# ViT block with product-key experts: third PSUM bank set for the one-hot rounds, two down products ahead, half-precision picks

## What was changed

1. **Three bank sets.** Round n takes the banks from `ROUND_BANKS[n % 3]`: 0, 6 or 2. Round n waits for product n - 3 instead of n - 2. Round 0 waits for 31 silus, round 1 for none, round 2 for all 32.
2. **PE's order.** Rounds 0 to 2, `opened(0)`, round 3, `opened(1)`, 8 blocks of `experts(0)`, round 4, round 5, 8 blocks, round 6, 8 blocks, round 7, 8 blocks. From tile 2 on the order is the one of before, `opened(j - 1)` standing ahead of the tile's first round for j of 3 and 4. `experts(0)` waits for products 0 to 3; round 4 stands behind its first share and not ahead of it.
3. **Ring of five.** `build_slots` 4 moves ahead of `best_pairs(4)`; behind product 3 stand three builds (5 to 7) and not four, and from product 4 on each product has its build.
4. **`places(4)`** moves from behind product 9 to ahead of the wait for the last silu; `weights` of tile 4 moves from behind product 11 to behind product 9.
5. **Picks in half precision.** `topf` and `self_` are float16; `topf` holds each index twice, so that pairs lie side by side. The comparison and the product cover both sides in one instruction each (512 elements in place of two times 256 in f32); one sum over 8 takes both sides, reading `oneh` with a step of 64 float16. All the numbers are integers up to 127, which float16 holds exactly.

```diff
-RING = 4
-FREE_FROM = EX - 1
+RING = 5
+ROUND_BANKS = (0, 6, 2)
 GATED = 16
 EXP_AT = 18
 SPLITS = 4
+FIRST = TT // ROUND
...
-        topf = sb("topf", [128, 2, FH, TOPK])
+        topf = sb("topf", [128, TOPK, 2 * FH, 2], F16)
...
-        self_ = sb("self_", [128, 2, FH, TOPK])
+        self_ = sb("self_", [128, 2 * FH * TOPK], F16)
         pick = sb("pick", [128, 2, FH, TOPK])
-        oneh = sb("oneh", [128, FH, TOPK, TOPK])
+        oneh = sb("oneh", [128, TOPK, 2 * FH * TOPK], F16)
...
-                chain(nc.vector.tensor_copy(topf[:, :, :, :], topi[:, :, :, :]))
+                chain(nc.vector.tensor_copy(topf[:, :, :, :], topi[:, :, :, :].rearrange("p s h i -> p i (s h)").unsqueeze(3)
+                                            .broadcast_to([128, TOPK, 2 * FH, 2])))
...
-                chain(nc.vector.tensor_copy(self_[:, :, :, :], sel[:, :, :, :]))
-                for p in range(2):
-                    behind()
-                    chain(nc.vector.tensor_tensor(oneh[:, :, :, :],
-                                                  self_[:, p].unsqueeze(3).broadcast_to([128, FH, TOPK, TOPK]),
-                                                  iota8.unsqueeze(1).unsqueeze(1).broadcast_to([128, FH, TOPK, TOPK]),
-                                                  ALU.is_equal))
-                    behind()
-                    chain(nc.vector.tensor_tensor(oneh[:, :, :, :], oneh[:, :, :, :],
-                                                  topf[:, p].unsqueeze(2).broadcast_to([128, FH, TOPK, TOPK]),
-                                                  ALU.mult))
-                    behind()
-                    chain(nc.vector.tensor_reduce(pick[:, p], oneh[:, :, :, :], AX.X, ALU.add))
+                chain(nc.vector.tensor_copy(self_[:, :], sel[:, :, :, :].rearrange("p s h k -> p (s h k)")))
+                behind()
+                chain(nc.vector.tensor_tensor(oneh[:, :, :].rearrange("p i (c t) -> p i c t", t=2),
+                                              by_pairs(self_[:, :]).unsqueeze(1)
+                                              .broadcast_to([128, TOPK, FH * TOPK, 2]),
+                                              iota_rep[:, 0:TOPK, :].unsqueeze(2)
+                                              .broadcast_to([128, TOPK, FH * TOPK, 2]), ALU.is_equal))
+                behind()
+                one = oneh[:, :, :].rearrange("p i (g c t) -> p (i g) c t", g=2 * FH, t=2)
+                chain(nc.vector.tensor_tensor(one, one, topf[:, :, :, :].rearrange("p i g t -> p (i g) t").unsqueeze(2)
+                                              .broadcast_to([128, TOPK * 2 * FH, TOPK // 2, 2]), ALU.mult))
+                behind()
+                chain(nc.vector.tensor_reduce(pick[:, :, :, :].rearrange("p s h k -> p (s h k)"),
+                                              oneh[:, :, :].rearrange("p i c -> p c i"), AX.X, ALU.add))
...
             logits(IC, TILES)
+            places(IC)
...
-                half = ps[:, 2 * (i % 2):2 * (i % 2) + 2, 0:QL * EX * w]
+                bank = ROUND_BANKS[i % 3]
+                half = ps[:, bank:bank + 2, 0:QL * EX * w]
...
-                if i == RING - 1:
-                    for ahead in range(RING, 2 * RING):
+                if i == FIRST - 1:
+                    for ahead in range(RING, FIRST + RING - 1):
                         build_slots(ahead)
-                elif RING < i < len(rounds) - RING + 1:
+                elif FIRST <= i < len(rounds) - RING + 1:
                     build_slots(i + RING - 1)
                 if i == 9:
-                    places(IC)
-                elif i == 11:
                     weights(IC, TILES, 2)
...
-                    pe.wait_ge(sil_ready, EX)
-                    pe.wait_ge(ld_ue, 16 * 4)
                     pe.wait_ge(ld_down, 16)
...
                 if lo == 0:
+                    if j == 0:
+                        pe.wait_ge(ld_ue, 16 * 4)
                     pe.wait_ge(g_ready, n_g)
...
-            for j in range(TILES):
-                n_g, done = n_p, 0
-                n_r = -(-valid(j) // ROUND)
+            def one_hot(n):
+
+                w = rounds[n][2]
+                bank = ROUND_BANKS[n % 3]
+                pe.wait_ge(slots_ready, n + 1)
+                if n == 0:
+                    pe.wait_ge(sil_ready, EX - 1)
+                if n == 2:
+                    pe.wait_ge(sil_ready, EX)
+                if n >= 3:
+                    pe.wait_ge(g_ready, n - 2)
+                for t in range(w):
+                    for a in range(2):
+                        for i in range(Q // QL):
+                            own = slice(QL * SLOTS * i, QL * SLOTS * (i + 1))
+                            last = mm(ps[:, bank + i, QL * EX * t:QL * EX * (t + 1)],
+                                      R[own, n % RING, t // 2, :, t % 2],
+                                      A[own, n % RING, t // 2, QL * a:QL * (a + 1), :, t % 2]
+                                      .rearrange("p q x -> p (q x)"),
+                                      start=(a == 0), stop=(a == 1))
+                last.then_inc(pe_p, 1)
+
+            for n in range(3):
+                one_hot(n)
+            opened(0)
+            one_hot(3)
+            opened(1)
+            share = EX // FIRST
+            experts(0, 0, share, FIRST)
+            one_hot(FIRST)
+            for i in range(1, FIRST):
+                one_hot(FIRST + i)
+                experts(0, share * i, share * (i + 1), FIRST)
+            n_p = 2 * FIRST
+            for j in range(2, TILES):
+                n_g, n_r = n_p, -(-valid(j) // ROUND)
+                if j >= 3:
+                    opened(j - 1)
                 for i in range(n_r):
-                    if j >= 1 and i == 0:
-                        opened(j - 1)
-                    w = min(ROUND, valid(j) - i * ROUND)
-                    pe.wait_ge(slots_ready, n_p + 1)
-                    if n_p < 2:
-                        pe.wait_ge(sil_ready, FREE_FROM + n_p)
-                    if n_p >= 2:
-                        pe.wait_ge(g_ready, n_p - 1)
-                    for t in range(w):
-                        for a in range(2):
-                            for i2 in range(Q // QL):
-                                own = slice(QL * SLOTS * i2, QL * SLOTS * (i2 + 1))
-                                last = mm(ps[:, 2 * (n_p % 2) + i2, QL * EX * t:QL * EX * (t + 1)],
-                                          R[own, n_p % RING, t // 2, :, t % 2],
-                                          A[own, n_p % RING, t // 2, QL * a:QL * (a + 1), :, t % 2]
-                                          .rearrange("p q x -> p (q x)"),
-                                          start=(a == 0), stop=(a == 1))
-                    last.then_inc(pe_p, 1)
+                    one_hot(n_p)
                     n_p += 1
-                    if j >= 1:
-
-                        hi = EX * (i + 1) // n_r
-                        experts(j - 1, done, hi, n_g)
-                        done = hi
+                    experts(j - 1, EX * i // n_r, EX * (i + 1) // n_r, n_g)
             opened(TILES - 1)
             experts(TILES - 1, 0, EX, n_p)
```

2 lines of the change are left out of this document (removed).

## The program it belongs to

```python
h = tok(x)                                 # 16 images of 96x96, 36 patches and a class token: T = 592 rows of D = 256
h = h + attention(layernorm(h))            # 16 heads, rotary, causal
x = layernorm(h)                           # hidden_states of the last layer
q = (x @ w_queries.T).reshape(b, t, 2, 4, 32)
sim = einsum('btphn,hkpn->pbthk', q, keys)            # 128 keys a side
sx, ix = top_k(sim[0], 8); sy, iy = top_k(sim[1], 8)
scores, pos = top_k((sx[..., :, None] + sy[..., None, :]).reshape(b, t, 4, 64), 8)
indices = take_along_axis(ix[..., :, None] * 128 + iy[..., None, :], pos)   # one of 4096 experts
ew = silu(einsum('btd,bthkd->bthk', x, down_embed[indices])) * softmax(scores)
h + silu(x @ w_gate.T) * (x @ w_up.T) @ w_down.T + einsum('bthk,bthkd->btd', ew, up_embed[indices])
```

## Baseline

| | us |
|---|---|
| median of 3 runs | 264.19 |
| the profiled execution's own time | 264.43 |
| its span, first to last instruction | 262.6 |
| PE busy in the span | 234.1 (89%) |
| DVE busy | 174.3 (66%) |
| ACT busy | 64.2 (24%) |
| POOL busy | 55.0 (21%) |

### Its profile

How to read it: one execution, slowest core, us unless ns; L and a number is a source line. 1 busy time by engine, 2 the same in 40 slices (tenths; PEclk the granted TensorE clock), 3 DMA queues, 4 the chain that set the end, 5 groups by cost and what they waited for, 6 DMA issues and landing times.

```text
span 262.6 us, 5557 instructions
## 1 busy us (share of the span) xinstructions
PE 234.1 (89%) x2308; PEld 197.6 (75%) x2308; DVE 174.3 (66%) x470; ACT 64.2 (24%) x118; POOL 55.0 (21%) x71
## 2 busy tenths in 40 slices
PE   0897984889876899999997999799999999999995
PEld 0896653768642599999997999678888888888763
DVE  0938199668886249999999995799659985421000
ACT  3701118334462242423327444300000000000000
POOL 5014147123432522514222530000000000000000
PEclk9999999999995899999999999889999999999999
DMA  7970000140103171152053410300000000000000
GB/s 251 386 233 0 0 1 0 15 150 24 34 20 96 50 238 42 42 200 76 9 168 114 148 51 2 96 0 2 0 22 2 0 22 0 22 0 2 20 0 14
DMA packets 14809, 16.78 MB, mean 64 GB/s; under 512 B 848, under 2 KB 13248, under 8 KB 14784
## 3 DMA queue, kind: packets, MB, share of 16 engines
q1 hardware_dynamic: 13776, 15.44, 18.2%
q10 hardware_dynamic: 1008, 0.99, 1.1%
HBM read 15.22 MB, written 1.21 MB: 63 GB/s over the span
## 4 chain that ended last, share of the span: by engine, by line
PE 60%; DVE 32%; issue 3%; ACT 2%; ACTq 1%; POOL 1%; DVEq 0%
PE ps L1146 27%; PE ps L1106 10%; PE ps L1136 4%; PE ps L891 4%; DVE topi L730 4%; PE ps L1166 4%; PE ps L966 3%; DVE top L727 3%; PE ps L1040 3%; DVE big L581 2%; DVE xn L541 2%; PE ps L916 2%; DVE stats L533 2%; DVE besti L746 1%; DVE oneh L757 1%
## 5 line engine op out<-in xcount | busy, mean ns | idle before, releaser
L1146 PE MATMUL ps<-ue,big 128*128 128x256 f32 (+1 forms) x320 | 73.2, 384 | 0.0
L1146 PEld LDWEIGHTS ps<-ue,big 128*128 128x128 f32 (+1 forms) x320 | 57.0, 182 | 10.8
L1106 PE MATMUL ps<-hn_hi,de_hi 128*128 128x296 f32 x128 | 38.8, 303 | 1.5 <-DVE actT L780 1.5
L1106 PE MATMUL ps<-hn_lo,de_hi 128*128 128x296 f32 x128 | 38.4, 300 | 0.0
L1106 PE MATMUL ps<-hn_hi,de_lo 128*128 128x296 f32 x128 | 38.3, 299 | 0.0
L859 DVE TENSOR_TENSOR big<-ps,big 128x1024 f32<-128x1024 f32 (+1 forms) x19 | 22.7, 1197 | 22.2 <-PE ps L1166 17.0
L506 ACT ACTIVATE big<-ps 128x592 f32<-128x592 f32 x32 | 21.2, 666 | 40.7 <-PE ps L1106 40.7
L1106 PEld LDWEIGHTS ps<-hn_hi,de_hi 128*128 128x128 f32 x128 | 24.1, 188 | 3.4 <-DVE actT L780 1.8
L1106 PEld LDWEIGHTS ps<-hn_hi,de_lo 128*128 128x128 f32 x128 | 24.2, 189 | 0.0
L1106 PEld LDWEIGHTS ps<-hn_lo,de_hi 128*128 128x128 f32 x128 | 24.0, 188 | 0.0
L380 POOL TENSOR_TENSOR de_lo<-de,de_hi 128x512 fp32r<-128x512 f32 x16 | 21.4, 1336 | 1.3
(11 more groups left out here) (131 smaller groups left out, 375.7 us busy)
## 6 DMA issues: line engine op xcount, KB each, us to landing
de<-in_down_t SPq DMA_DIRECT2D x16, 256.0 KB, 2.9
ue<-in_up_e SPq DMA_DIRECT2D x4, 1024.0 KB, 5.6
big<-in_patches SPq DMA_DIRECT2D x6, 296.0 KB, 4.9
big<-in_w_tok ACTq DMA_DIRECT2D x6, 128.0 KB, 5.3
big<-in_w_qkv SPq DMA_DIRECT2D x1, 768.0 KB, 8.4
h_scratch<-big SPq DMA_DIRECT2D x5, 111.0 KB
downT<-in_wdown_t SPq DMA_DIRECT2D x1, 512.0 KB, 8.6
slots<-in_gate_t SPq DMA_DIRECT2D x1, 512.0 KB, 3.7
```

The source lines that it names most:

```text
L1106: last = mm(ps[:, dense_bank(e) + a, 0:HALF], half[:, (e // 2) % SPLITS, k, own], src[:, k, a * HALF:(a + 1) * HALF], start=(n == 0), stop ...
L1146: last = mm(acc, sil[:, e, j * 128:j * 128 + Q * v], ue[:, e, :], start=False, stop=(e == EX - 1))
```

## Expected

PE bounds the kernel, full but for holes ahead of block 18 (1.53 us) and at the rounds, where its clock fell. Terms 1.53 + 2.24 + 1.23 = 5.00 us gave 259.2, with slightly late DVE 259.3 us; range 258.8 to 261.0.

## Measured

The edit saved 1.4% of the run time.

| | before | after |
|---|---|---|
| median of 4 runs each, on one chip, us | 264.23 (264.04 to 264.32) | 260.13 (259.86 to 262.01) |
| ratio after to before | | 0.9861 (0.9813 to 0.9908) |
| the profiled execution's own time | 264.43 | 259.86 |
| its span | 262.6 | 258.1 |
| first `best_keys` (MAX8) starts | 95.04 | 94.19 |

The account below looks back on a forecast made before the run.

Parts of the forecast that it names:

- the sum with a step is slow: Rival at L766: reading 16-bit numbers 128 bytes apart doubles time per element to 1.22 us; 260.5 or 259.4; chance 0.12.
- a late product 0: Rival that bank sets don't free PE: first product over 1.10 behind round 0 costs one for one; 260.8; chance 0.06.
- the forecast's own: Main case for the whole kernel: 259.3 us, with its own range 258.8 to 259.9; chance 0.67.
- The price of the sum: Picks on DVE: sum over 512 elements 0.69 us, three instructions 1.65 a tile instead of 2.74, saving 1.09.
- Term one: Ahead of block 18: faster picks remove PE's whole 1.53 us idle time; -1.35 at worst if POOL takes tiles' gains.
- DVE ahead of the products: Ahead of product 0: moved build and `places(4)`, 4.43 us, hide in DVE's 4.24 wait given the picks' gain; cost nothing, at most 0.35.
- Term two: Round 0 to first experts: DVE's path of 6.45 us, longer than PE's 6.04, replaces 8.69; -2.24 us.
- Term three: After the first experts: `opened(1)` already done saves 1.82, round 4 still to do costs 0.59; -1.23 us.
- The clock did not fall: Answers the rival that PE's clock falls at the rounds all the same: 260.8, or 262.6 with both `opened` at half clock; chance 0.12.
- Slower than before: Rival at the picks and `places(4)`: three pick instructions reaching x = 3.2 us outweigh the other terms; chance 0.03.
- The signs named ahead: Right if no idle before block 18, clock 1.00 at 162-170, `opened` 1.8 each, experts about 169.2, last silu releasing product 0.
- signs named against: Wrong if clock 0.50 behind round 3, L766 over 1 us, product 0 late behind `places(4)`, or PE idle behind 173.

Follow-up runs that it names:

- run 5: Changed kernel with the sum over 8 reading neighbours instead of numbers 64 apart (output wrong, timing only): median 260.36 us, ratio 0.9813.
- run 9: Changed kernel with ring of four, `places(4)` back behind product 9, and one-hot table laid out so the sum reads neighbours: median 258.92 us, ratio 0.9789.
- 12: The version of run 9 measured again, unaltered, beside the changed kernel on one chip: median 259.19 us, ratio 0.9773.
- run 3: Changed kernel with `places(4)` moved back behind product 9: median 258.79 us, ratio 0.9786.
- run 2: Kernel before with the new half-precision picks alone: median 264.11 us, ratio 0.9995.
- Run 4: Changed kernel with PE's order of before; bank sets, ring and DVE's order kept: median 261.77 us, ratio 0.9896.

## Review

### Why the prediction was right, and where it was not

The time predicted was 259.3 us with a range of 258.8 to 261.0, and the median came at 260.13, 0.8 above the one and within the other. The sum was 5.00 us; the stretch gave 3.65, so the forecast missed by 1.35, and that the median looks closer by 0.5 is luck. The case that came is the rival "the sum with a step is slow" (chance 0.12) together with a late product 0 (0.06), not the forecast's own (0.67). The range held because it had been widened to take most of these in.

**The price of the sum, the mis-sized term.** The prediction took 0.69 us for L766, with 0.42 and 1.22 as ends, from rows of sums over neighbours. It measured 1.09, and run 5 shows that the step of 64 elements is the cause (0.686 without it). The other two instructions were right to 0.01 us. So the three take 2.05 us from step to step (161.41 to 163.46, where the next instruction starts) in place of 1.65, and a tile's saving is 0.69 and not 1.09.

**Term one, -1.53, measured -1.07.** The mechanism was told right and then not carried through. The prediction said that POOL keeps its times and DVE slides against them, and that only the last tile's gain and L773's 0.42 may remain. That is what came:

```profile
104.73 0.77 DVE L781 SCALAR_TENSOR_TENSOR actT<-slots,ps 128x592 f32<-128x592 f32 x1
...
126.91 0.76 DVE L781 SCALAR_TENSOR_TENSOR actT<-slots,ps 128x592 f32<-128x592 f32 x1
...
138.35 0.76 DVE L781 SCALAR_TENSOR_TENSOR actT<-rows,ps 128x592 f32<-128x592 f32 x1
```

The gated products of the changed kernel come 11.09 us apart for the first three (104.73, 115.82, 126.91), as they did before (11.10): each tile's saving was lost again at the next L735, which took 0.99 us in the second to fourth tile. The second tile's conversion in the kernel before took 0.29:

```profile
111.43 0.29 DVE L736 CAST topf<-topi 128x64 f32<-128x64 uint32 x1
```

One tile's 0.66 (0.69 less 0.03 for the longer first conversion) and L773's 0.42 (0.61 before, 0.19 now) make 1.08; the last gated product starts 44.16 us behind the first `best_keys` in place of 45.23, 1.07 less. With the sum at 0.69 the last tile's 1.09 and the 0.42 would have covered the 1.53, as the prediction said. So this term failed by the same price. It was also priced too low at its end: with no hole left, in runs 5, 9 and 12, round 0 comes 1.79 to 1.82 us earlier and not 1.53, as a wait costs PE more than its idle time (below). The Trainium skill ("SBUF — State Buffer", section "Who interferes with whom"), says of GpSimd and DVE that whichever issues first holds the shared pair for its whole instruction and the other blocks. The rows in run 5 agree in kind for both orders: 0.99 for the conversion and 1.51 for L737 behind POOL, 1.55 in place of 1.29 for POOL behind L737. Behind the conversion POOL took 1.35, only 0.06 more, so its own delay is smaller there than the rest of DVE's instruction.

**DVE ahead of the products, taken as nothing, measured 1.04.** This is the step that cost most, since term two lost it in full. The prediction had 1.72 - G, and G as 1.5 at least. G is the 1.07 above. The rest with measured sizes: the build 1.65 as predicted, `places(4)` 3.07 (160.88 to 163.95) in place of 2.78, the last silu 1.09 earlier, and 0.48 between `places(4)` and product 0, which the prediction did not have: 1.65 + 3.07 + 1.09 + 0.48 - 4.24 - 1.07 = 0.98; the rest is steps between neighbours. Product 0 starts 2.14 behind round 0 in place of 1.10. The rule that it is then lost one for one was right, as the table shows: 7.49 worked out, 7.50 measured.

**Term two, -2.24, measured -1.19.** The missing 1.05 us is the late product 0 alone. DVE's path, 5.21 + 0.14 behind product 0, was right to the hundredth. PE's own, 6.04 against 6.16 (run 3), was right in part by luck: three rounds took 1.55 to 1.56 and not 1.80, while `opened(0)` took 1.96 in the changed kernel and `opened(1)` 2.10 in run 3 (168.04 to 170.14), and not 1.82. But with product 0 on time it starts at 0.80 and not at 1.10, so PE's path decides, at 6.16, and a version without the late product wins 2.53 here. That run 3's stretch is 5.00 less, the number of the sum, is chance: its terms are 1.06, 2.53 and 1.41. What the prediction had wrong is the reason for the 8.69 before. It blamed the clock for `opened(0)` at 3.70 us; run 2 showed that build 4 held round 4 to the same moment. The number came out unharmed, since the new order takes round 4 off that path and the clock stayed up as well.

**Term three, -1.23, measured -1.37.** Run 4 gives 1.24 for the order by itself, from the first experts to the last tile's (73.00 and 71.76 us). The kernel before has 73.03 there, so the term was right; the other 0.10 lies behind the start of the last tile's experts (16.64 us to the end before, 16.54 in the changed kernel), where the span is no finer than 0.1.

**The rivals.** The clock did not fall at the rounds in the changed kernel, in two profiles of two, and the mean clocks of its ten runs (0.987 in eight, 0.980 in two) speak for all of them. Slower than before had the right place, `places(4)` and the picks, and needed x = 3.2 us; x is 2.05. The bank sets do free PE. The signs named ahead came out as follows: the clock at 1.00, product 3 as releaser, the two neighbours of the sum and no idle time of PE behind 173 right; idle time ahead of block 18 still 0.46 us, both `opened` at 1.96 and 1.99 where 1.8 was named, the first experts at 169.80 where 169.2 was, and product 0 behind DVE's own work, all wrong. "L766 over 1 us" and "product 0 late behind `places(4)`" came, two of the four signs named against.

### What to carry to other kernels

Work that is moved into an engine's wait has to fit in it with the pieces moved beside it: here one build or one `places(4)` was free and both cost 1.35 us. Before a saving is put down to a stall, list every releaser of the instruction behind it; `opened(0)` at half clock and build 4 ended within 0.1 us of each other, and the timeline showed no wait there at all. When a layout is changed to make two operations faster, price the third that reads the same table in the new step: the layout of run 9 kept the two at 0.43 us and the sum at 0.69.
